# Pre-norm transformer block on one core: norms on ScalarE, block division on GpSimd, eight moves from either queue, a third residual buffer, gate and up as three float32r passes

**Profiler page.** The page is one execution under the profiler, slowest core; times in us unless marked ns, Lnnn a source line. Parts: engine busy times, 40 slices in busy tenths (PEclk is TensorE's granted clock), DMA queues, the critical chain, the costliest instruction groups (busy, mean ns, idle before and its releaser), DMA issues.

```text
span 1279.4 us, 34444 instructions
## 1 busy us (share of the span) xinstructions
PE 1199.7 (94%) x9610; PEld 845.8 (66%) x9610; DVE 1174.1 (92%) x3845; ACT 947.8 (74%) x2766; POOL 828.5 (65%) x1321
## 2 busy tenths in 40 slices
PE   6888999999999999999999999999999999999755
PEld 4555666676767677676767777767677676767544
DVE  5999899999999999999999999999999999999854
ACT  6766887787778778787877878787877778787411
POOL 2544456766667676666677766666776766767635
PEclk9998999999999999999999999999999999999976
DMA  4644656565556656556665655656565655656610
GB/s 100 155 125 123 162 150 165 143 163 146 144 153 160 161 148 158 152 144 161 156 157 151 159 144 148 162 149 168 145 160 142 154 154 150 162 145 161 164 36 17
DMA packets 132510, 185.35 MB, mean 145 GB/s; under 512 B 40328, under 2 KB 66784, under 8 KB 132320
## 3 DMA queue, kind: packets, MB, share of 16 engines
q1 hardware_dynamic: 107744, 141.17, 43.4%
q10 hardware_dynamic: 24576, 41.98, 13.0%
HBM read 11.04 MB, written 4.19 MB: 12 GB/s over the span
## 4 chain that ended last, share of the span: by engine, by line
PE 64%; DVE 11%; SPq 9%; issue 6%; ACT 6%; ACTq 1%; POOL 1%; DMA 1%; DVEq 1%; POOLq 0%
PE bank L250 17%; PE bank L266 16%; SPq L444 7%; PE bank L375 6%; PE bank L212 5%; PE bank L214 4%; PE bank L213 4%; PE bank L331 3%; ACT sc L604 3%; PE bank L361 3%; DVE sc L809 3%; PE bank L333 3%; DVE w_in L832 1%; ACTq L715 1%; DVE squares L832 1%
## 5 line engine op out<-in xcount | busy, mean ns | idle before, releaser
L604 ACT ACTIVATE sc<-sc,negmax 128x512 f32<-128x512 f32 (+3 forms) x1024 | 561.8, 550 | 226.2 <-DVE negmax L809 193.2
L507 POOL TENSOR_SCALAR sc<-sc,rinv 128x512 f32<-128x512 f32 (+3 forms) x1024 | 547.1, 553 | 254.4 <-DVE rinv L820 250.1
L809 DVE CUSTOM_DVE_ANT_0 sc<-bank,mask 128x512 f32<-128x512 f32 (+3 forms) x1024 | 437.8, 483 | 42.9 <-PE bank L250 25.3
L250 PE MATMUL bank<-k_sb,q_sb 64*128 64x512 f32 (+3 forms) x2048 | 316.6, 444 | 19.2 <-ACT zT L639 14.3
L266 PE MATMUL bank<-pT,v 128*64 128x128 f32 x5120 | 313.0, 278 | 21.2 <-DMA pT<-w_in 9.9
L266 PEld LDWEIGHTS bank<-pT,v 128*64 128x64 f32 x5120 | 282.0, 138 | 62.7 <-issue 56.4
L250 PEld LDWEIGHTS bank<-k_sb,q_sb 64*128 64x128 f32 x2048 | 169.6, 186 | 157.0 <-issue 117.2
L832 DVE STREAM_TRANSPOSE w_in<-sc 128x1024 f32<-128x1024 f32 (+1 forms) x192 | 198.2, 1042 | 7.6 <-POOL sc L507 7.6
L832 DVE STREAM_TRANSPOSE squares<-sc 128x1024 f32<-128x1024 f32 (+1 forms) x192 | 194.8, 1040 | 0.3 <-POOL sc L507 0.2
L604 ACT ACTIVATION_READ_ACCUMULATOR sc<-sc,negmax 128x1 f32 x1024 | 192.3, 188 | 0.0
L375 PE MATMUL bank<-zT,wo_sb 128*128 128x512 f32 x256 | 135.5, 611 | 0.0
(11 more groups left out here) (113 smaller groups left out, 1643.8 us busy)
## 6 DMA issues: line engine op xcount, KB each, us to landing
pT<-squares SPq DMA_DIRECT2D x768, 80.0 KB, 2.2
pT<-w_in SPq DMA_DIRECT2D x768, 80.0 KB, 2.2
pT<-squares ACTq DMA_DIRECT2D x256, 80.0 KB, 2.4
pT<-w_in ACTq DMA_DIRECT2D x256, 80.0 KB, 2.4
x_in<-ttn_normalized_resid_pre SPq DMA_DIRECT2D x16, 256.0 KB, 4.7
x<-ttn_normalized_resid_pre SPq DMA_DIRECT2D x16, 256.0 KB, 3.4
out_x<-y_out SPq DMA_DIRECT2D x32, 128.0 KB, 2.7
w_in<-in_L_attn_Qs SPq DMA_DIRECT2D x2, 256.0 KB, 4.2
```

The source lines that it names most:

```text
L250: last = nc.tensor.matmul(to[a][:, at:at + m], q_sb[rows, hs % 2, P * i:P * i + P], k_sb[rows, hs % 2, 0:m], start=True, stop=True)
L507: last = nc.gpsimd.tensor_scalar(p, p, rinv[:, h % 2, a, i:i + 1], 1.0, ALU.mult, ALU.mult)
L604: last = nc.scalar.activation(p, p, ACT.Exp, scale=-1.0, bias=negmax[:, he % 2, a, i:i + 1], accum_out=rsum[:, he % 2, a, i:i + 1])
L809: last = nc.vector.tensor_tensor_reduce(out=sc[:, h % 2, a, AT[i]:AT[i] + m], in0=bank_at[f"S{c}{a}", h][:, at:at + m], in1=mask[:, SEQ - ...
```

**Timings so far.**

| | us |
|---|---|
| runs, median of three | 1278.18 (1277.7 to 1280.59) |
| the profiled execution, its own time | 1281.17 |
| its span, first to last instruction | 1279.4 |
| PE busy in the span | 1199.7 (94%) |
| DVE busy | 1174.1 (92%) |
| ACT busy | 947.8 (74%) |
| POOL busy | 828.5 (65%) |
| mean granted TensorE clock | 0.982 of full speed |

**Reference program.**

```python
def fp4_quant_dequant(x):                      # blocks of 16 along the last dim
    scale = max(|xb|) / 6.0;  scale = maximum(scale, 1e-12)
    xn = xb / scale
    idx = searchsorted(_MID, |xn|)             # nearest of 0, 0.5, 1, 1.5, 2, 3, 4, 6
    return _GRID[idx] * sign(xn) * scale

gate = fp4(x) @ fp4(w_gate).T                  # 128 -> 352
y    = fp4(x) @ fp4(w_up).T
h    = silu(gate) * y
out  = fp4(h) @ fp4(w_down).T                  # 352 -> 128
```

**Change tried.**

- The last step of both layer norms, (x - mean) * rstd, goes from VectorE (`x_norm`, `f_norm`) to ScalarE, as x * rstd + bias. The bias, -mean * rstd, is a new small VectorE instruction (`x_bias`, `f_bias`), and the first half's norm has a lead FNORM of its own.
- The division by the block scale (`xq4`, `hq4`) goes from VectorE to GpSimd (`xq_units`, `hq_units`); VectorE keeps a small product of the reciprocal with SHRINK.
- Four of the sixteen moves go from SP to ScalarE's queue: eight each, those of ScalarE between its other instructions.
- The residual tile `x1` has three buffers in place of two, and its load a lead RES of 17 in place of 11.
- `gate_up` runs as `split3` on high and low halves of `xqT` and of the two weights. A new VectorE subtraction per duo, `xq_low`, makes the low half of `xqT`.
- For the very last duo the last three rounding steps go from GpSimd to VectorE (`xq_end`, `hq_end`).
- At the start both x tiles are loaded first, and the first half of wq from ScalarE's queue.
- The order of the calls and some leads are new on every engine.

```diff
-    FSTAT, FX1, FX2, FXT, FUP, FH1, FH2, FH3, FH4, FHT, FY = 9, 8, 8, 7, 6, 5, 3, 2, 2, 0, -1
+    FSTAT, FNORM, FX1, FX2, FXT, FUP, FH1, FH2, FH3, FH4, FHT, FY = 10, 9, 8, 7, 6, 5, 4, 3, 2, 1, 1, -1
...
-                    nc.tensor.matmul(take_bank("gate", k, gate_taken, k + 1)[:, 0:NI], xqT[:, j, :], wgT[:, :], start=True,
-                                     stop=True).then_inc(gate_done, 1)
-                    nc.tensor.matmul(take_bank("up", k, h_done, k + 1)[:, 0:NI], xqT[:, j, :], wuT[:, :], start=True,
-                                     stop=True).then_inc(up_done, 1)
+                    st = [v[:, j, :] for v in (xqT_hi, xqT_lo)]
+                    split3(take_bank("gate", k, gate_taken, k + 1)[:, 0:NI], st,
+                           [w[:, :] for w in (wg_hi, wg_lo)]).then_inc(gate_done, 1)
+                    split3(take_bank("up", k, h_done, k + 1)[:, 0:NI], st,
+                           [w[:, :] for w in (wu_hi, wu_lo)]).then_inc(up_done, 1)
...
-                if b is not None:
+                for b in [0, 1] * (b == 0) + [b] * (b is not None and b > 1):
...
-                    for d in range(3):
+                    for d in range(2):
                         for c in range(4):
                             g = (c + d) % 4
                             sp.dma_start(pT[32 * c:32 * c + 32, h % 2, g, :, :],
...
+                def hq_units():
+                    if h1 is None:
+                        return
+                    pool.wait_ge(hq_rec, h1 + 1)
+                    if h1 > 1:
+                        pool.wait_ge(hq_set, h1 - 1)
+                    nc.gpsimd.tensor_tensor(blocks(hy[:, h1 % 2, :]), blocks(hh[:, h1 % 2, :]),
+                                            over_block(hr[:, h1 % 2, :], P, 2 * HBLK), ALU.mult).then_inc(hq_unit, 1)
...
+                def f_norm():
+                    if fc is None:
+                        return
+                    act.wait_ge(f_biased, fc + 1)
+                    if fc > 1:
+
+                        act.wait_ge(xq_unit, fc - 1)
+                    for j in range(2):
+                        last = nc.scalar.activation(fn[:, fc % 2, P * j:P * j + P], x1[:, fc // 2 % 3, 2 * (fc % 2) + j, :],
+                                                    ACT.Identity, bias=fbias[:, fc % 2, j:j + 1],
+                                                    scale=frstd[:, fc % 2, j:j + 1])
+                    last.then_inc(f_normed, 1)
...
+                def xq_low():
+                    if fx is None:
+                        return
+                    dve.wait_ge(xqt_high, fx + 1)
+
+                    if fx > 0:
+                        dve.wait_ge(up_done, 2 * fx)
+                    nc.vector.tensor_tensor(xqT_lo[:, :, :], bank_at["xqT", fx][:, 0:2 * P].rearrange("p (j m) -> p j m", j=2),
+                                            xqT_hi[:, :, :].bitcast(f32), ALU.subtract).then_inc(xqt_taken, 1)
```

More of the change, by code:

```diff
@@ L384, in do @@
                 scores(2)
+                values()
                 gate_up(0)
+                project(1)
+                oproj()
+                gate_up(1)
+                project(0)
                 x_turn()
+                down()
+                vproj()
                 fin()
[L388 to L390 removed]
+                xq_turn()
                 hq_turn()
[L392 to L396 removed]
             walk(do)
@@ L703, in take_hq, with x_norm, move @@
                                          ACT.Copy).then_inc(ht_taken[1], 1)
-                def move(c):
+                def x_norm():
+                    if b2 is None:
+                        return
+                    act.wait_ge(x_biased, b2 + 1)
+                    if b2 > 0:
+                        act.wait_ge(xt_done, b2)
+                    for j in range(NT):
+                        last = nc.scalar.activation(xn[:, j, :], x_in[:, b2 % 2, j, :], ACT.Identity, bias=xbias[:, j:j + 1],
+                                                    scale=xrstd[:, j:j + 1])
+                    last.then_inc(x_normed, 1)
+                def f_norm():
+                    if fc is None:
+                        return
+                    act.wait_ge(f_biased, fc + 1)
[6 more added lines that the diff above has]
+                    last.then_inc(f_normed, 1)
+                def move(c, d):
                     if hm is None:
@@ L1018, in do @@
                 row_max(1, 0)
+                row_max(2, 0)
+                hq2()
                 row_max(2, 1)
-                hq5()
-                f_norm()
+                hq3()
                 row_max(1, 1)
                 xq1()
-                hq2()
-                row_max(2, 0)
-                xq2()
-                hq6()
-                turn(1)
-                xq3()
-                x_norm()
-                turn(2)
-                swiglu1(0)
-                xq4()
-                hq3()
-                f_stats2()
-                output()
                 invert(0)
                 turn(0)
-                swiglu1(1)
-                swiglu2(0)
-                xq5()
+                swiglu1(0)
+                turn(1)
+                x_bias()
+                hq4()
+                f_bias()
+                swiglu2(0)
+                swiglu1(1)
+                hq5()
+                xq2()
+                turn(2)
+                xq3()
+                invert(1)
+                residual()
+                invert(2)
+                xq4()
+                xq5()
+                f_stats1()
+                hq6()
+                xq6()
+                xq_end()
+                swiglu2(1)
                 x_low()
-                residual()
-                invert(1)
-                swiglu2(1)
+                hq_end()
+                output()
+                xq_low()
+                f_stats2()
                 x_stat()
-                hq4()
-                xq6()
-                invert(2)
             walk(do)
```

231 lines of the change are left out of this document (141 added, 90 removed).

**Outcome.** Run time went down by 1.5%.

The changed kernel takes 1258.92 us (median of 4 runs, 1257.26 to 1259.58) against 1278.18 (4 runs, 1277.7 to 1280.59): a ratio of 0.9852, 95% interval 0.9834 to 0.9871. The forecast was 1250, the range 1228 to 1274.

What follows compares the result with a forecast made beforehand. TensorE's own work was taken to set the 9.22 us slot, VectorE 0.3 behind. Terms -19 - 3 - 2.5 - 4 = -28.5 against the profiled 1281.17 gave 1252.7, so 1250 for the median; range 1228 to 1274.

Steps and rivals of the forecast that it cites:

- The rival with VectorE as the bound: GpSimd's new products hold VectorE 0.5 us a slot, so it needs 9.1 and becomes the bound: 1257 us, chance 0.12.
- Gate and up, -19: On TensorE, twelve passes at 0.16 us replace plain float32 products: 0.65 us saved per duo, 19 us over 29 duos.
- the dear end (0.23): Gate and up passes keep 0.23 us whatever their columns: 5.5 us lost in all; as a rival 1274 us, chance 0.05.
- Order, -3: On TensorE, `x_turn` no longer stands between scores and values: 0.2 us for each of 16 sequences, 3 us saved.
- VectorE, no credit: VectorE's work falls 27 us, from 8.84 to about 8.6 us a slot, staying behind TensorE; no time credited.
- ScalarE and the queues, nothing: ScalarE rises from 7.3 to 7.6 us a slot; its queue's eight moves stay hidden, SP's fewer issues give nothing.
- GpSimd: GpSimd's new products raise it from 6.4 to 6.9 us a slot; load harmless, `hq9` must precede TensorE's `hq_turn`.
- The rounding was not late: Rival: `hq9` ends behind `hq_turn` and TensorE waits once per duo; 1289 us at 1.3 us late, chance 0.09.
- the margin: In the middle, GpSimd's `hq9` was estimated to finish 1 us before TensorE's `hq_turn` needs it, with no wait.
- Start, -2.5: At the start, loading the second x tile first was taken to save 2.5 us of at most 2.99.
- End, -4: At the end, 2.5 us from even move issue and 3 from an earlier `fin`, less 1.5: net 4 us saved.
- The 1.5 that I had set against the gain: In the last duos, the norm's way over ScalarE and the product on GpSimd lie bare, costing 1.5 us.

Runs made afterwards that it cites:

- the low part first in the tail: Changed kernel with duo 30's `xq_low` made ahead of duo 31's rounding on VectorE, not behind it: 1253.07 us, ratio 0.9799.
- both ends mended: Changed kernel with duo 30's `xq_low` earlier, last two duos' division and rounding and the first norm on VectorE, second x load behind the biases: 1254.34 us, ratio 0.9819.

**Why the prediction was right, and where it wasn't.**

The number holds, and of the middle even the second decimal (9.05 forecast, 9.04 measured). The account behind it doesn't: errors of both signs cancelled, so that the second decimal is luck. Of the 28.5 us forecast between two executions 23.9 came, and 19.3 between the medians. The rival with VectorE as the bound gave 1257, nearer than 1250, but in the changed kernel VectorE is busy 8.54 us of 9.09 and not the bound.

*Gate and up, -19.* A pass takes 0.16 as forecast, and the dear end (0.23) is out. But the term was mis-sized: 0.45 us a duo, 13 for the 29 duos counted, since in the new order the plain products lose 0.2 a duo as well (1.92 + 0.45 = 2.37 in place of 2.57). Taking the passes back costs 8.1 in the middle and gains 6.9 at the end, so that as built they bring one or two microseconds; with the low part first in the tail they bring about 9 (ratio 0.9799 against 0.9871).

*Order, -3.* The price of 0.2 holds (0.19 from start to start, 0.24 by the parts). I counted `x_turn` alone. The table gives 0.07 a slot for transposes, `fin` and `down`, some 9 us over 128 slots, and the plain products' 0.2 a duo came back in other slots: the part of the projections is 2.95 before and with plain gate and up.

*VectorE, no credit.* This is the step that failed. It said that an engine with 8.6 to 8.8 us of work stays beside a slot of 9.05 and costs nothing. With the norms and divisions back VectorE is 95.6% busy and the middle 33 us longer; the relief was not a reserve but in the new order a condition of the whole gain. What the comparison left out is VectorE's waits for others at fixed places of its order, 29 us of 950 in the changed kernel against 5 before, 0.3 a slot: busy time alone is not what an engine needs of a slot. The chain of waits in the earlier trace rows was 18 us of one place, and could not tell that; followed over all of 200 to 1150 us, the chain of the kernel before lies on TensorE for 79%, on VectorE for 6%, and on ScalarE and the issues of both queues for 9%. Whether the relief alone would have shortened the kernel before stays open.

*ScalarE and the queues, nothing.* Busy 7.72 a slot, near the 7.6 forecast, and the even split of the moves is free in the middle. It is free, but not hidden: ahead of its exponentials ScalarE sits idle 42.6 us of 950 for which the profile names no other engine, with four moves on its queue 6.5. The 36 us cost nothing, since the middle is the same. Two effects I didn't price: the wait of the scores for `zT` is gone from the middle, 0.10 a slot or 13 us, and the scores are stretched by 0.09 a slot, 12 us, part of it until ScalarE's q and k come. The first did not come back when VectorE got its work back (0.77 with norms and divisions there), so I put it down to the new order, in which `take_z` stands earlier in ScalarE's queue; no run moved `take_z` alone, and which reordering took it away is not shown.

*GpSimd.* 6.73 a slot. The rounding was not late in the middle: TensorE's waits for `hq` (11.5 us, 2 times) both lie in the tail, so the margin held. VectorE held by GpSimd happened, in the middle on one small instruction a duo, 0.16 us a slot (last section) against the 0.5 that the rival put, and on more of them in the tail.

*Start, -2.5: nothing came.* The wait for the second x tile is gone, but the first norm takes longer: 1.65 us on ScalarE here against 1.11 on VectorE in the run with the norms back, and there the first exponential starts 1.7 us earlier. The norm's longer time is 0.54 of these 1.7; 0.47 lie ahead of it (8.97 against 8.50), and where the rest arises is not shown. The rows are of the changed kernel and of that run:

```profile
8.97 1.65 ACT L751 ACTIVATE xn<-x_in,xbias,xrstd 128x128 f32<-128x128 f32 x4
10.66 1.11 PE L312 MATMUL bank<-ident,xn 128*128 128x128 f32 x4 [1.95 <-ACT xn L751]
```

```profile
8.50 1.11 DVE L930 TENSOR_SCALAR xn<-x_in,xmv,xrstd 128x128 f32<-128x128 f32 x4
```

*End, -4: -1.1 came.* The first half did better than forecast: `fin`, which the earlier trace rows have at 1232.75, 32.7 us behind the last exponential's start, starts 24.5 behind it, and the last residual ends 25.9 behind it (1202.48 + 0.69 - 1177.3).

```profile
1201.84 0.60 PE L321 MATMUL bank<-ident,attnT 128*128 128x128 f32 x4
```

```profile
1202.48 0.69 DVE L944 TENSOR_TENSOR x<-bank,x 128x512 f32<-128x512 f32 x1
```

Then the last duos gave 7 of these 8 us back. The 1.5 that I had set against the gain was too little for a tail in which VectorE and GpSimd work in turn and `xq_low` queues behind them; 4.2 of it are that one place. (The 7.63 us of issue that the prediction set against 2.11 of landing are those of twelve moves, 0.64 each.)

**What to carry to other kernels.**

When two engines stand at 96 and 99%, take neither for the bound from a stretch of the chain: undo each part of the change by itself, and put each part alone on the kernel before. Here the part with the largest price gave 8 us in the middle and took 7 of them back at the end, and the part with no price was what the rest stood on. Ask of each engine what it needs of a slot, its waits for others included, and see which one finds its input ready. Work that is added to a chain (a low part, a copy) can be cheap in the middle and lie bare in the tail, so give the tail its own order: moving one call did it here, and that version, 1253.07 us, beats both kernels. An instruction handed to another engine must stand there early enough for the first one that waits for it; a wrong place cost 8.6%.

**What the runs showed of the hardware.**

VectorE is held by GpSimd for whole instructions. In the middle of the changed kernel it is `fbias`, of two elements a row: it took 0.15 us at 1192.22 with GpSimd silent, but 0.72 in the median of the 26 between 200 and 1150 us, and every one of them ended 14 to 19 ns behind GpSimd's `hq9`. This is its row over the whole run (durations in ns):

```profile
L972 DVE SCALAR_TENSOR_TENSOR fbias<-fmv,frstd x32: 119/707/1347, 145.6 to 1210.7; 128x2 f32<-128x2 f32 x32
```

In the tail (rows above) a VectorE instruction that takes 0.27 us in the median took 1.74 and ended 0.15 behind GpSimd's. The run with both ends mended has the counterpart on one line of code: three instructions beside GpSimd, and the same three for the next duo with GpSimd silent. VectorE's timeline first, then GpSimd's:

```profile
1215.75 1.79 DVE L1126 TENSOR_TENSOR xq_y<-xq_y,xq_e 128x256 f32<-128x256 f32 x1
1217.57 1.77 DVE L1128 TENSOR_TENSOR xq_y<-xq_y,xq_e 128x256 f32<-128x256 f32 x1
1219.38 1.49 DVE L1131 TENSOR_TENSOR xq<-xq_y,xq_scale 128x256 f32<-128x256 f32 x1
...
1222.72 0.43 DVE L1126 TENSOR_TENSOR xq_y<-xq_y,xq_e 128x256 f32<-128x256 f32 x1
1223.18 0.42 DVE L1128 TENSOR_TENSOR xq_y<-xq_y,xq_e 128x256 f32<-128x256 f32 x1
1223.64 0.42 DVE L1131 TENSOR_TENSOR xq<-xq_y,xq_scale 128x256 f32<-128x256 f32 x1
```

```profile
1215.59 1.67 POOL L532 TENSOR_TENSOR hq_y<-hq_y,hq_e 128x704 f32<-128x704 f32 x1 [2.59 <-DVE hq_e L1110]
1217.34 1.73 POOL L538 TENSOR_TENSOR hq_y<-hq_y,hq_e 128x704 f32<-128x704 f32 x1
1219.14 1.45 POOL L546 TENSOR_TENSOR hq<-hq_y,hq_scale 128x704 f32<-128x704 f32 x1
```

The profile shows the loss as a long busy time of VectorE, not as a wait, which is why no view of waits names it. The low part, with one operand in PSUM, is not stretched: in the run with the low part first it took its 0.42 while GpSimd worked.

```profile
1200.99 1.67 POOL L531 TENSOR_TENSOR hq_y<-hq_y,hq_e 128x704 f32<-128x704 f32 x1
...
1201.98 0.42 DVE L1026 TENSOR_TENSOR xqT_lo<-bank,xqT_hi 128x256 fp32r<-128x256 f32 x1
```

The Trainium skill, SBUF — State Buffer, section on who interferes with whom, has it so: an instruction of VectorE with two inputs in SBUF, or a `tensor_scalar` in one of its fast modes, contends with a GpSimd instruction that reads SBUF, and one with at most one input there, outside those modes, does not. The durations above agree, 1.79 against 0.43 and 0.42 unstretched.

The tail also has TensorE's lower clock. The engine had waited 2.38 us ahead of `hq_turn` at 1208.66, 3.48 at 1217.16 and 6.25 at 1224.10; the passes of duo 30 then stand 0.29 apart (1224.56 to 1224.85), in a stretch with a granted clock of 0.50 (1.2 GHz) where those of duo 29, at 1.00 (2.4 GHz), stood 0.16 apart (1204.36 to 1204.52). The windows of the changed kernel:

```profile
1204.00:1207.00 3.00, 2.19 (x12) 1.90 (x12) 1.82 (x5) 0.93 (x2) 2.76 (x4) 1.00 0.00 0
...
1224.00:1227.00 3.00, 2.90 (x10) 2.90 (x11) 1.08 (x3) 0.46 (x1) 0.00 (x0) 0.50 0.00 0
```
